# Embedding stage: text loaded first over one queue, engines in the order text, patches, own rows

**Profile.** How to read it: one execution, slowest core, us unless ns; L and a number is a source line. 1 busy time by engine, 2 the same in 40 slices (tenths; PEclk the granted TensorE clock), 3 DMA queues, 4 the chain that set the end, 5 groups by cost and what they waited for, 6 DMA issues and landing times. The chain is left out here.

```text
span 473.9 us, 8520 instructions; the slowest of 8 cores (469.0 to 473.9 us)
## 1 busy us (share of the span) xinstructions
PE 437.0 (92%) x3107; PEld 331.6 (70%) x3107; DVE 287.0 (61%) x685; ACT 249.0 (53%) x507; POOL 163.2 (34%) x120
## 2 busy tenths in 40 slices
PE   4835999999999999999999999999899989999995
PEld 3724679777777777777766656568867967788884
DVE  1667584575555555555667999969558565445443
ACT  1644455544444444444368966746254547566662
POOL 3000069200552656649303613140039010244440
PEclk9676998799999999999999999999999879999998
DMA  8910794004499998540030300000085000567600
GB/s 178 262 38 1 201 259 93 0 1 114 138 315 295 291 287 279 136 96 0 2 135 0 102 0 1 1 1 1 0 200 151 2 8 1 118 147 167 156 1 26
DMA packets 26254, 49.81 MB, mean 105 GB/s; under 512 B 3747, under 2 KB 18956, under 8 KB 25572
## 3 DMA queue, kind: packets, MB, share of 16 engines
q1 hardware_dynamic: 25074, 46.94, 37.8%
q10 hardware_dynamic: 1138, 2.32, 1.8%
HBM read 48.92 MB, written 0.29 MB: 104 GB/s over the span
## 5 line engine op out<-in xcount | busy, mean ns | idle before, releaser
L1230 DVE TENSOR_TENSOR ex_lo<-PS,ex_hi 128x372 bf16<-128x372 f32 x108 | 58.8, 545 | 70.8 <-ACT ex_hi L1185 70.3
L853 POOL TENSOR_TENSOR ex_ul<-ex_f 128x1536 bf16<-128x1536 f32 (+1 forms) x18 | 39.2, 2177 | 135.3 <-DMA ex_fd<-ex_down_dram 135.3
L1135 PE MATMUL PS<-ex_fd,ex_hi 128*124 128x192 bf16 x324 | 80.5, 249 | 0.9 <-DVE ex_lo L1230 0.9
L1137 PE MATMUL PS<-ex_fd,ex_lo 128*124 128x192 bf16 x324 | 80.0, 247 | 0.0
L1136 PE MATMUL PS<-ex_dl,ex_hi 128*124 128x192 bf16 x324 | 78.9, 244 | 0.0
L1185 ACT ACTIVATE ex_hi<-PS 128x372 bf16<-128x372 f32 x108 | 51.9, 481 | 38.5 <-DVE PS L1216 37.0
L1114 PE MATMUL PS<-ex_xh,ex_f 128*128 128x372 bf16 x168 | 54.4, 324 | 0.9 <-issue 0.8
L1117 PE MATMUL PS<-ex_xr,ex_f 128*128 128x372 bf16 x168 | 54.8, 326 | 0.0
L1118 PE MATMUL PS<-ex_xr,ex_rl 128*128 128x372 bf16 x168 | 54.7, 326 | 0.0
L1116 PE MATMUL PS<-ex_xh,ex_ul 128*128 128x372 bf16 x168 | 54.6, 325 | 0.0
L1115 PE MATMUL PS<-ex_xl,ex_f 128*128 128x372 bf16 x168 | 54.5, 324 | 0.0
(11 more groups left out here) (312 smaller groups left out, 879.2 us busy)
## 6 DMA issues: line engine op xcount, KB each, us to landing
ex_f<-ex_up_dram SPq DMA_DIRECT2D x28, 384.0 KB, 8.5
ex_fd<-ex_down_dram SPq DMA_DIRECT2D x18, 576.0 KB, 10.3
ex_f<-ex_up_dram SPq DMA_DIRECT2D x10, 768.0 KB, 7.3
ex_f<-ex_up_dram SPq DMA_DIRECT2D x16, 192.0 KB, 6.3
mm_wr<-mm_wr_dram SPq DMA_DIRECT2D x1, 2304.0 KB, 15.6
mm_wr<-emb_dram ACTq DMA_DIRECT2D x6, 352.0 KB, 16.4
mm_wi<-mm_wi_dram SPq DMA_DIRECT2D x2, 1024.0 KB, 12.7
mm_wo<-mm_wo_dram SPq DMA_DIRECT2D x1, 1728.0 KB, 15.9
```

The costliest lines, as they stand in the source:

```text
L853: po.tensor_tensor(self.ul[:, h, :], self.f0[:, h, :], self.high(self.f0, h, every), ALU.subtract)
L1135: pe.matmul(y, hi[:, c % NB, t], dh, start=(c == 0 and j != 1), stop=False)
L1137: ins = pe.matmul(y, lo[:, c % NB, t], dh, start=False, stop=(c == IC - 1 and j != 0))
L1230: v.tensor_tensor(lo[:, c % NB, :], up_bank(n), hi[:, c % NB, :], ALU.subtract).then_inc(lo_ready, 1)
```

**Timings so far.**

- time, median of 3 runs: 476.13 us (476.0 to 476.27)
- the profiled execution's own time: 475.69 us
- its span (slowest core): 473.9 us
- spans of the 8 cores: 469.0 to 473.9 us
- busy: TensorE, VectorE, ScalarE, GpSimd: 92%, 61%, 53%, 34%
- mean granted TensorE clock of the slowest core: 0.950
- DMA: 49.81 MB, mean 105 GB/s

**Reference program.**

```python
def _L0_tok_ref(x, W, b):                       # x: 32 images 3x64x64, patches of 16x16
    patches = x.reshape(B, C, h, PATCH, w, PATCH).transpose(0, 2, 4, 3, 5, 1)
    patches = patches.reshape(B, h * w, PATCH * PATCH * C)
    return jnp.einsum('bnd,ed->bne', patches, W) + b

h = _L0_tok_ref(x, L0_tok_W, L0_tok_b)          # 16 tokens per image
h = jnp.concatenate([h, txt], axis=1)           # + 77 text tokens, 192 wide
h = h + _L0_attn_ref(_layernorm(h, axis=-1), ...)

def _L0_attn_ref(x, qkv_weight, ...):
    global_max_x = jnp.abs(x).max(axis=(0, 1))  # over all 32 samples
    max_weight = jnp.abs(qkv_weight).max(axis=0)
    channel_scale = _round_ln_pow2(global_max_x ** ALPHA / max_weight ** (1.0 - ALPHA))
    ...
# then: a mixture of experts, a memory mixer, a second attention, a second mixture of experts
```

**Patch.** All text groups are loaded first, over SyncE's queue, with the identity after the second; the bias and the patch chunks follow on the same queue (ScalarE issued them before), then the own text rows and the attention weights. ScalarE takes all text groups before the patch results; VectorE takes text, image, own rows in this order, and the two weight maxima move to behind the own rows' statistics and to the end. TensorE turns the text maximum first and the image maximum last; its filling products go from 24 to 20 at the start, from 8 to none between the turns, and from 10 to 14 at the end.

```diff
             def _(sp):
-                sp.dma_start(k.ident[:, :], a["c_ident"]).then_inc(unit_in, 16)
...
                 text(0)
-                sp.dma_start(*aw.loads[0]).then_inc(weight_in[0], 16)
                 text(1)
+                sp.dma_start(k.ident[:, :], a["c_ident"]).then_inc(unit_in, 16)
+                text(2)
+                text(3)
+                sp.dma_start(bp[:, :], a["tok_b"]).then_inc(fixed_in, 16)
+                for c in range(KC):
+                    sp.dma_start(emb[:, c, :], a["emb"][:, c, :]).then_inc(chunk_in[c], 16)
                 for q in range(B):
                     for row, p, t, n in rows_of(q * L + NP_, NTXT):
                         sp.dma_start(k.H[p:p + n, t * D:(t + 1) * D], a["txt"][q, row:row + n, :]).then_inc(joined, 16)
-                text(2)
-                text(3)
-                sp.dma_start(*aw.loads[1]).then_inc(weight_in[1], 16)
+                for c in range(2):
+                    sp.dma_start(*aw.loads[c]).then_inc(weight_in[c], 16)
                 loads(sp)
...
                 setup_vector(v)
                 scale_of(0)
-                largest_weight(0, 128)
                 spread_of(1)
                 scale_of(1)
                 largest(0)
                 spread_of(2)
                 scale_of(2)
                 largest(1)
+                spread_of(3)
+                scale_of(3)
+                largest(2)
                 spread_of(IMAGE)
                 scale_of(IMAGE)
-                spread_of(3)
-                scale_of(3)
+                largest(3)
                 spread_of(OWN)
-                largest(2)
-                largest_weight(1, D1)
-                largest(IMAGE)
+                largest_weight(0, 128)
                 scale_of(OWN)
                 for t in range(NTILE):
                     v.tensor_scalar(xt[:, t, :], row_of(NST + t), ...
-                largest(3)
+                largest(IMAGE)
+                largest_weight(1, D1)
                 v.wait_ge(turned, 1)
...
-                k.keep_busy(pe, 24)
+                k.keep_busy(pe, 20)
...
-                turn(0, mag[:, NPT - 1, :], 128, slice(0, 128))
+                turn(0, tok[0:TTP, NTT - 1, :], TTP, slice(0, TTP))
                 for j in range(NTILE):
...
-                k.keep_busy(pe, 8, 0)
-                turn(1, tok[0:TTP, NTT - 1, :], TTP, slice(128, 128 + TTP)).then_inc(turned, 1)
-                k.keep_busy(pe, 10, 0)
+                turn(1, mag[:, NPT - 1, :], 128, slice(TTP, TTP + 128)).then_inc(turned, 1)
+                k.keep_busy(pe, 14, 0)
...
                 mw.load_small(act)
-                for c in range(KC):
-                    act.dma_start(emb[:, c, :], a["emb"][:, c, :]).then_inc(chunk_in[c], 16)
-                act.dma_start(bp[:, :], a["tok_b"]).then_inc(fixed_in, 16)
                 setup_scalar(act)
...
-                root(0)
-                sizes(0)
-                root(1)
-                sizes(1)
+                for g in TEXT:
+                    root(g)
+                    sizes(g)
                 for m in range(NPT):
                     act.wait_ge(mm, m + 1)
                     act.activation(tok[:, NTT + m, :], k.PS[:, m, 0:D], ACT.Copy).then_inc(ev, 1)
-                root(2)
-                sizes(2)
                 root(IMAGE)
                 sizes(IMAGE)
-                root(3)
-                sizes(3)
                 root(OWN)
```

**Effect.** Change in run time: +2.2%.

| | before | after |
|---|---|---|
| time, median | 476.06 us (475.79 to 476.27) | 512.5 us (486.51 to 539.28), 4 executions |
| ratio after to before | | 1.0223 (1.0203 to 1.0244): 2.2% slower |
| profiled execution: time, span | 475.69, 473.9 us | 486.51, 484.7 us |
| spans of the 8 cores | 469.0 to 473.9 us | 461.2 to 484.7 us |

In two of the four executions after the change the four cores of one die had a mean clock of 0.80 and took 528 to 538 us; the ratio leaves these two out and goes by three executions at 486.4 to 487.1 us, two of them timed beyond the four. The prediction was 469.8 us, faster.

What follows compares the result with a forecast made beforehand. The serial kernel's embedding was taken as bound less by bytes than by a late-starting chain through VectorE and ScalarE. Minus 5.5, minus 1.8, plus 1 saved about 6.3 us: 469.8 us, range 466.8 to 473.8.

Steps and rivals of the forecast that it cites:

- The stage's saving: Embedding, the kernel's first stage, ending near 46 us: about 6.3 us saved, from minus 5.5, minus 1.8 and plus 1.
- the first text: Start of the embedding: text group 0, loaded alone first, lands at 5 to 6 us; VectorE got it at 10.90 before.
- image statistics: Embedding, after the text work and patch products: they start at about 26 instead of 31.4 us, 5.5 us earlier.
- the tail: End of embedding: loses text 3's statistics or a text reduction (about 3 us), gains the first weight maximum (1.2 us): minus 1.8.
- What the stage saves should reach the end nearly whole: Embedding to kernel end: everything later waits for this serial stage, so nearly all of the 6.3 us shortens the total.
- The other side: Patch products at low TensorE clock end past 31 us, gain gone, attention slower: 478 us; chance of slower 0.07.

**Why the prediction was wrong.**

The main cause: in the measured result, the new order brought TensorE's clock to 0.81 of full speed from about 18 or 22 us to 181 us on four of eight cores, and this cost more than the stage gave. The cores without it took 461 to 466 us, those with it 482 to 485 us, in one execution of one program; from 100 to 165 us, with TensorE busy throughout, a core at 0.81 did 447 products where one at 1.00 did 530. 0.81 lies between TensorE's two levels of 1.2 and 2.4 GHz. In every other execution of the new kernel in that session six or all eight of the cores took 481 us or more.

- **The stage's saving (predicted 6.3 us): right, in part by luck.** Its end, read at the next block's first load, moved from 46.17 to 39.73 us on the slowest core, by 6.4 us. The terms missed in opposite directions: the first text was taken up at 8.09 us instead of the estimated 5 to 6, image statistics came 3.2 us earlier instead of 5.5, and the tail from there to the last reduction shrank by 4.5 us (14.2 to 9.6) instead of 1.8; the filling products at the end (14 in 2.73 us, where 10 had taken 1.25 us) then held the block 1.2 us longer behind that reduction than before.
- **"What the stage saves should reach the end nearly whole": the step that failed.** It took the clock of the later stages as given; in the kernel before it was 1.00 on all cores from 96 to 372 us. In its place the runs showed 0.81 to 181 us on four cores: the other four did keep the saving (461 to 466 us against 469 to 474), these lost 10 to 15 us. The step does hold where 0.81 is short: run again in another session, the new kernel took 469.5 us against 476.7 us, 1.5% faster, near the predicted 469.8 us. So the sum was right for a kernel whose later clock is left alone, and what decided the measured sign stood outside it.
- **What brings 0.81 on in this stage: the patch products in one piece, with real data.** Before, loads that came between kept the chunks apart on most cores (3.3 us of waiting between them on the slowest), and part of the products ran at 0.50. After, the text is all in first, the chunks land behind each other, and on the slowest core the products run for 8.3 us with no waiting in between. Three things speak for these products. In the measured result 0.81 began while at least one core of the pair was in its patch products, 4 to 7 us after their start on that core; run again later, the new kernel had it on all eight cores, beginning at 20.3 to 21.3 us, near the end of these products. With the identity as their stationary operand, all loads, engines and timing kept, it came on no core before 121 us in one session (474.2 us) and before 320 us in another (469.5 us), the second of which was the one where the new kernel had it on all eight. With the chunks spread out over the text passes it did not come in the stage at all in the one session (477.0 us), and in the other (472.3 us) on two cores, on which it stood already before the first patch product or at its start. The filling products ahead of them are not needed: without them (474.4 us) 6 of 8 cores still had it. Nor is the rush of loads: with the old order, and the products held back until the loads were in and then run in one piece (488.2 us), 2 of 8 cores had it. One piece is not enough by itself: with the products held back, six cores ran them in one piece without 0.81, and in the measured result cores 1 and 7 did so at the full pace. Whether it takes all cores at once, and what picks the pairs, no run shows. Apart from the first, these runs are from later sessions; that the 160 us of the measured result would go away with the identity or the spread chunks was not tried there.
- **How dear it is: set by how long it lasts, and this differs.** In the measured result it was there again behind each stretch at 0.50, for some 160 us from first to last on both pairs. When the same kernel was run again later it stayed 2.5 to 6 us, and was back behind the stretch at 0.50 on one core only, until 15 us after its start; the products that began it were the same. Why, no run shows: these sessions ran on different chips, or at least at different times. Nor was it tried whether spreading the chunks keeps the kernel fast where 0.81 lasts 160 us, since no later session had that. Spreading them costs 2.8 us by itself (472.3 against 469.5 us).
- **The other side, as predicted** (patches at the lower level of 1.2 GHz past 31 us and a cold start of attention, 478 us) did not happen: on the slowest core the products ran at full pace until 0.81 began, and were done by 23.8 us; on cores 0 and 6 the first of them did run at the lower level, and all were done by 24.5 us even so. The outcome was on that side for another reason.

The Trainium skill's page "TensorE: Matmul & The Clock Gate", section "Seeing it yourself", tells of a current limiter that takes a die to 13/16 of the clock once three of its cores run dense matmuls, for as long as the load lasts, and doesn't act on operands of zeros. The 0.81 of the rows agrees with 13/16 (0.8125), and the identity's run, nearly all products by zero, agrees with the last part. The rest differs here, and the measurement decides: cores 0 and 1 kept 1.00 while cores 2 and 3 of the same die had 0.81, and in the kernel before all eight cores ran the dense products of 100 to 165 us at 1.00 (532 of them on its slowest core).

**What to carry to other kernels.**

A shorter early stage pays at the end only if the clock stays: when a change packs products that waited on loads into one dense piece on all cores, the granted clock of every core, behind the change as well as in it, has to be read before the sum by durations is trusted. When cores of one program differ by several per cent, compare a fast and a slow core of the same execution stretch by stretch; here that showed where the time went without any further run. And a result that hangs on how long a lower clock lasts should be timed in more than one session: here the same kernel was 2.2% slower in one and 1.5% faster in another.

**What the runs showed of the hardware.**

- The granted clock has a reading of 0.81 beside 0.5 and 1.0. In the measured result's trace it began at nearly the same time on two neighbouring cores (18.5 and 18.3 us on cores 2 and 3; 22.2 and 22.4 us on cores 4 and 5) and spared the other pair of each die; the new kernel run again later had it on all four pairs.
- Once begun it outlasted what began it: 8.3 us of products, then 0.81 to 181 us, back behind each stretch at 0.50 and ending in the middle of dense products. In another session the same kernel had it for 2.5 to 6 us, and on one core once more until 15 us after its start.
- What the products multiply matters: 48 products of the same shape at the same time brought 0.81 on with the patches (8 of 8 cores) and not with the identity (none of 8), in one session.
- One queue was no slower than two: 316 and 308 GB/s from 10 to 20 us on two cores after the change, with all large loads on SyncE's queue, against 273 before with two. The Trainium skill's page "Trainium Kernel Development and Optimization", section "Key Constraints", says that queues of several engines run on the same 16 DMA engines; the rows agree.
